# Convolution output one tile later, key copies ahead of statistics, normalisation two tiles deep, and key SiLU and gates in the last key batch

## The edit

Nothing that is computed changes; steps are put in another order. In the slots `conv_out` of a tile is emitted behind the `conv_in` of the next tile (`late_out`). In the key part ACT's copy of the PSUM tile (`conv_y`) is a step of its own, ahead of that slot's `norm`. The scaling of a tile follows its statistics two tiles later instead of one, and there are five x buffers, the fifth taken from an output buffer; the first four turns are spread between the norms. The gates, the keys' SiLU of batches 0 to 2, two squares and the first half of the key norm go into the slots of batch 3, and `k_stage` keeps the rest. The load of most constants is issued later. `merge_a` of a unit goes ahead of `merge_b` of the one before, and two lanes may start at an earlier slot.

```diff
@@ -132,7 +132,7 @@
 
     p_off = top - NS * 24 * 128 * 4
     S_ = Map(p_off)
-    X = [S_.new([128, D]) for _ in range(4)]
+    X = [S_.new([128, D]) for _ in range(4)] + O[2:3]
     XN = [S_.new([128, D]) for _ in range(2)] + O[0:2]
     wm, modn = [S_.new([128, 4, 512])], S_.new([128, 2, D])
     wm.append(S_.new([128, 4, 512]))
@@ -259,12 +259,14 @@
 
     def norm(n):
         step("norm", n=n)
-        if 4 <= n + 3 < 16:
+        if 5 <= n + 3 < 16:
             step("load_x", n=n + 3)
 
-    def batch_in(b):
+    def turn_x(b):
         for n in range(4 * b, 4 * b + 4):
             step("turn_x", n=n)
+
+    def mods(b):
         for k in range(4):
             step("mod", b=b, k=k)
 
@@ -292,27 +294,70 @@
             step("load_w", j=j + 2)
         return h
 
+    pairs = {"n": 0, "free": [("a_mod", 16), ("a_mod", 16)]}
+
+    def take():
+        p = pairs["n"] % 2
+        pairs["n"] += 1
+        return p, pairs["free"][p]
+
+    def pfree(p, tok):
+        pairs["free"][p] = tok
+
+    def k2_sum(half):
+        p, free = take()
+        step("k2", half=half, bank=4 + 2 * p, free=free)
+        pfree(p, ("a_k2c", half + 1))
+
+    def k_side(m):
+        if m == 0:
+            step("table", set="silu_and_others")
+            step("k_silu", b=0)
+            step("k_silu", b=1)
+        elif m == 1:
+            step("k2_square", g=0)
+            step("k2_square", g=1)
+        elif m == 2:
+            step("table", set="natural_log_exp_and_others")
+            p, free = take()
+            step("gates", p=p, free=free)
+            pfree(p, ("v_gates", 1))
+            step("table", set="silu_and_others")
+        else:
+            step("k_silu", b=2)
+            k2_sum(0)
+
     norm(0)
     norm(1)
     step("mod_row", r=0, bank=0)
     norm(2)
-    hw = [split_w(0), split_w(1)]
+    step("turn_x", n=0)
     norm(3)
+    step("turn_x", n=1)
     step("mod_row", r=1, bank=1)
     norm(4)
+    step("turn_x", n=2)
+    norm(5)
+    step("turn_x", n=3)
+    hw = [split_w(0)]
     for r in (0, 1):
         step("mod_turn", r=r, n=r, dst=r, bank=r)
         release(r, tick("v_turn"))
-    batch_in(0)
+    mods(0)
+    hw.append(split_w(1))
+    norm(6)
+    norm(7)
     hw += [split_w(2), split_w(3)]
-    for n in range(5, 9):
-        norm(n)
+    norm(8)
+    norm(9)
+    step("load_cst")
     ahead = [project(hw[0], 0, 1)]
     tap = 0
     for b in range(4):
         for m in range(4):
             if m == 0 and b < 3:
-                batch_in(b + 1)
+                turn_x(b + 1)
+                mods(b + 1)
             if (b, m) == (3, 0):
                 wh["free"][0] = ahead[-1][1]
                 nxt = split_w(4)
@@ -320,16 +365,20 @@
                 nb = b + (m == 3)
                 ahead.append(project(hw[(m + 1) % 4], nb, (m + 1) % 4 + 1))
             i, t = ahead.pop(0)
+            if m:
+                step("conv_y", j=m - 1, bank=i, done=t, tap=tap)
+                tick("a_conv")
+            if b < 2:
+                norm(4 * b + 10 + m)
             if m == 0:
                 step("ab", b=b, bank=i, done=t)
                 release(i, tick("v_ab"))
             else:
                 step("conv", j=m - 1, bank=i, done=t, b=b, tap=tap)
                 tap += 1
-                tick("a_conv")
                 release(i, tick("v_tap", 3))
-            if b < 2:
-                norm(4 * b + 9 + m)
+            if b == 3:
+                k_side(m)
         if b == 1:
             step("load_mod", r=2)
             step("load_mod", r=3)
@@ -338,38 +387,14 @@
...
     def k_stage():
-        p, free = take()
-        step("gates", p=p, free=free)
-        pfree(p, ("v_gates", 1))
-        step("table", set="silu_and_others")
-        for b in range(4):
-            step("k_silu", b=b)
-            if b == 1:
-                step("k2_square", g=0)
-                step("k2_square", g=1)
+        step("k_silu", b=3)
         step("k2_square", g=2)
+        step("k2_square", g=3)
         yield
         yield
+        k2_sum(1)
         yield
-        for half in range(2):
-            p, free = take()
-            step("k2", half=half, bank=4 + 2 * p, free=free)
-            pfree(p, ("a_k2c", half + 1))
-            if half == 0:
-                step("k2_square", g=3)
-                yield
-            yield
         p, free = take()
         step("k2_turn", bank=4 + 2 * p, free=free)
         pfree(p, ("v_k2", 4))
@@ -453,18 +478,18 @@
 
     def merge(s):
         for w in range(5):
+            if w < 4:
+                p, free = take()
+                step("merge_a", u=4 * s + w, p=p, free=free)
+                pfree(p, tick("a_mg", 2))
             if w:
                 p, free = take()
                 step("merge_b", u=4 * s + w - 1, p=p, free=free)
                 pfree(p, tick("v_mg", 2))
-            if w < 4:
-                p, free = take()
-                step("merge_a", u=4 * s + w, p=p, free=free)
-                pfree(p, tick("a_mg", 2))
             yield
 
-    lanes = [[(0, 1, k_stage()), (4, 2, inverse_1(0)), (4, 2, inverse_1(1)), (6, 2, inverse_1(2)),
-              (8, 2, inverse_1(3)), (0, 2, merge(0), "inverse", 1), (0, 2, merge(1)), (0, 2, merge(2)),
+    lanes = [[(0, 1, k_stage()), (4, 2, inverse_1(0)), (4, 2, inverse_1(1)), (4, 2, inverse_1(2)),
+              (4, 2, inverse_1(3)), (0, 2, merge(0), "inverse", 1), (0, 2, merge(1)), (0, 2, merge(2)),
               (0, 2, merge(3))],
              [(0, 3, inverse_2(), "kk", 16)],
              [(0, 1, late_mods())]]
@@ -501,6 +526,16 @@
         step("store_u", o=o, act=t_act, tile=tile, b=b)
         o_free[o] = tick(f"d_scrU{o}", 16)
         stored[(tile, b)] = o_free[o]
+
+    late_out = []
+
+    def put_out():
+        while late_out:
+            y, tap_, tile, b = late_out.pop()
+            o = os_["n"] % 3
+            os_["n"] += 1
+            step("conv_out", y=y, o=o, tap=tap_, free=o_free.get(o))
+            tail_of(o, tick("a_cout"), tile, b)
 
     wn = 5
     ahead = [project(nxt, 0, wn)]
@@ -521,25 +556,26 @@
             i, t = ahead.pop(0)
             if slot == 0:
                 side(0)
-            o = os_["n"] % 3
-            os_["n"] += 1
             if tile >= 9:
+                put_out()
+                o = os_["n"] % 3
+                os_["n"] += 1
                 step("gate", bank=i, done=t, o=o, free=o_free.get(o))
                 a = tick("a_gate")
                 release(i, a)
+                tail_of(o, a, tile, b)
             else:
                 y = ys["n"] % 2
                 step("conv_in", j=3 + tile, bank=i, done=t, y=y, n=ys["n"], tap=tap)
                 tick("a_conv")
+                put_out()
                 for k in range(3):
                     step("conv_tap", j=3 + tile, bank=i, y=y, tap=tap, d=k)
                 left[1] = min(left[1], 2)
                 tap += 1
                 release(i, tick("v_tap", 3))
-                step("conv_out", y=y, o=o, tap=tap, free=o_free.get(o))
-                a = tick("a_cout")
                 ys["n"] += 1
-            tail_of(o, a, tile, b)
+                late_out.append((y, tap, tile, b))
             if (n, b) == (14, 2):
                 p_end = count["proj"]
                 step("load_u", u=0)
@@ -817,9 +853,9 @@
     def sync(e):
         def load_x(n):
             u = order[n]
-            if n >= 4:
-                e.wait_ge(sem("v_xn"), n - 3)
-            e.dma_start(X[n % 4][:, :], x[u % 4, (u // 4) * 128:(u // 4) * 128 + 128, :]).then_inc(sem(f"d_x{n % 4}"), 16)
+            if n >= 5:
+                e.wait_ge(sem("v_xn"), n - 4)
+            e.dma_start(X[n % 5][:, :], x[u % 4, (u // 4) * 128:(u // 4) * 128 + 128, :]).then_inc(sem(f"d_x{n % 5}"), 16)
 
         def load_mod(r):
             i = MODS[r]
@@ -845,11 +881,13 @@
                 load_x(2)
                 load_x(3)
                 load_w(0)
+                load_x(4)
                 load_w(1)
                 e.dma_start(cwt[:, :, :], cw).then_inc(sem("d_small"), 16)
                 e.dma_start(nwt[:, :], nw).then_inc(sem("d_small"), 16)
                 e.dma_start(dtbt[:, :], dtb).then_inc(sem("d_small"), 16)
                 e.dma_start(nexpA[:, :], alog).then_inc(sem("d_small"), 16)
+            elif kind == "load_cst":
                 e.dma_start(cs[:, 128:NX], cst[:, 128:NX]).then_inc(sem("d_cst"), 16)
             elif kind == "load_x":
                 load_x(st["n"])
@@ -1338,13 +1376,13 @@
                     e.wait_ge(*at_least(st["free"]))
                 e.wait_ge(sem(f"d_w{j % 2}"), 16 * (j // 2 + 1))
                 act(WH[h][:, :, :], Wraw[j % 2][:, :, :], ACT.Copy).then_inc(sem("a_whi"), 1)
-            elif kind in ("conv", "conv_in"):
-                j, b = st["j"], st.get("b")
+            elif kind in ("conv_y", "conv_in"):
+                j = st["j"]
                 tap_ = st["tap"]
                 if st["tap"] == 0:
                     e.wait_ge(sem("d_small"), 64)
```

(41 more changed lines are left out.)

## What the kernel has to compute

```python
def attn(hidden, Wq, Wk, Wv, Wa, Wb, Wg, Wo, conv_wq, conv_wk, conv_wv, A_log, dt_bias, norm_weight):
    q = short_conv(hidden @ Wq, conv_wq).reshape(b, t, 6, 64)     # 4 taps, then SiLU
    k = short_conv(hidden @ Wk, conv_wk).reshape(b, t, 6, 64)
    v = short_conv(hidden @ Wv, conv_wv).reshape(b, t, 6, 128)
    beta = sigmoid(hidden @ Wb)
    g = -exp(A_log) * softplus(hidden @ Wa + dt_bias)
    o = gated_delta_rule(q, k, v, g, beta)        # recurrence over t
    gate = (hidden @ Wg).reshape(b, t, 6, 128)
    o = o * rsqrt(mean(o * o, -1) + EPS) * norm_weight * silu(gate)
    return o.reshape(b, t, 768) @ Wo

mod = (silu(c) @ wmod).reshape(4, 6, 1, 512)
sa, ca, ga, sb, cb, gb = (mod[:, i] for i in range(6))   # ga, gb also kept away from 0
h = layernorm(x) * (1 + ca) + sa                          # x: (4, 512, 512) float32
x = x + ga * attn(h, ...)
h = layernorm(x) * (1 + cb) + sb
x = x + gb * ffn(h, w_gate, w_up, w_down)                 # hidden size 2048
```

## Where the time went without the edit

| what | value |
|---|---|
| time, median of 3 runs | 1212.74 us (1211.46 to 1213.43) |
| the profiled execution: own time / span | 1211.25 us / 1209.5 us |
| busy share: PE, DVE, ACT, POOL | 90%, 51%, 31%, 17% |
| mean granted TensorE clock | 0.949 |
| PE busy, 0 to 20 / 20 to 40 / 60 to 80 us | 7.90 / 13.07 / 14.52 us |
| PE busy, 80 to 100 / 100 to 120 / 120 to 140 us | 20.00 / 9.76 / 17.14 us |
| granted clock, 100 to 120 / 120 to 140 us | 0.80 / 0.77 |
| PE busy, 450 to 600 us | 150.00 us |

### Its profile

One profiled execution on the slowest core, in us unless ns is written; L12 is line 12 of the kernel. 1 busy time (PEld: TensorE's weight loads), 2 busy tenths in 40 slices (PEclk: granted clock), 3 DMA queues, 4 the chain that ended last, 5 costly groups with the idle time before them and its releaser, 6 DMA issues. The chain is left out here.

```text
span 1209.5 us, 18627 instructions
## 1 busy us (share of the span) xinstructions
PE 1084.8 (90%) x7396; PEld 876.5 (72%) x7396; DVE 617.9 (51%) x991; ACT 369.5 (31%) x668; POOL 204.7 (17%) x169
## 2 busy tenths in 40 slices
PE   4786989999678799999977899999999999999996
PEld 3564556776466688888854678888888888888885
DVE  3654443799665357767744343433334433334356
ACT  4345347423333433333314421212111122112110
POOL 1132021000100645545521300000000000000023
PEclk9788899999988799999997899999999999999998
DMA  5310423533642735566542210100000010101024
GB/s 205 91 67 17 140 49 80 161 96 96 147 81 65 164 85 127 119 161 163 124 118 54 95 53 1 53 1 30 23 27 27 1 53 1 53 1 61 1 79 165
DMA packets 147350, 94.72 MB, mean 78 GB/s; under 512 B 93376, under 2 KB 124352, under 8 KB 147136
## 3 DMA queue, kind: packets, MB, share of 16 engines
q1 hardware_dynamic: 147264, 93.53, 28.7%
HBM read 62.05 MB, written 31.46 MB: 77 GB/s over the span
## 5 line engine op out<-in xcount | busy, mean ns | idle before, releaser
L988 PE MATMUL ps<-t,t 128*128 128x512 f32 (+9 forms) x6528 | 1022.9, 340 | 76.3 <-DVE t L1602 15.4
L988 PEld LDWEIGHTS ps<-t,t 128*128 128x128 f32 (+5 forms) x6528 | 811.6, 170 | 267.2 <-issue 55.6
L1561 DVE TENSOR_TENSOR t<-ps,t 128x512 f32<-128x512 f32 (+4 forms) x306 | 209.3, 701 | 272.0 <-PE ps L988 256.5
L1293 ACT ACTIVATE t<-t 128x512 fp32r<-128x512 f32 (+10 forms) x330 | 185.2, 577 | 407.8 <-DVE t L1561 202.3
L1561 DVE TENSOR_TENSOR t<-t,t 128x512 fp32r<-128x512 f32 (+14 forms) x206 | 158.5, 773 | 133.8 <-ACT t L1293 125.7
L1293 ACT ACTIVATE t<-ps 128x512 f32<-128x512 f32 (+4 forms) x193 | 107.9, 566 | 331.7 <-PE ps L988 324.0
L2068 POOL TENSOR_TENSOR t<-t,t 128x512 f32<-128x512 f32 x15 | 19.5, 1301 | 473.8 <-DVE t L1561 470.1
L1653 DVE SCALAR_TENSOR_TENSOR t<-ps,t,t 128x511 f32<-128x511 f32 (+2 forms) x108 | 80.7, 747 | 35.2 <-ACT t L1293 32.4
L996 PE MATMUL ps<-t,t 128*128 128x128 f32 (+1 forms) x388 | 65.5, 309 | 36.5 <-DVE t L1566 18.1
L996 PEld LDWEIGHTS ps<-t,t 128*128 128x128 f32 (+1 forms) x388 | 50.5, 160 | 49.4 <-issue 20.2
L1293 ACT ACTIVATE t<-ps,t 128x512 f32<-128x512 f32 (+2 forms) x96 | 56.7, 618 | 16.6 <-PE ps L988 8.8
(11 more groups left out here) (50 smaller groups left out, 236.3 us busy)
## 6 DMA issues: line engine op xcount, KB each, us to landing
scrU<-t SPq DMA_DIRECT2D x60, 256.0 KB, 2.4
t<-in_wf SPq DMA_DIRECT2D x16, 768.0 KB, 4.3
t<-scrU SPq DMA_DIRECT2D x32, 288.0 KB, 4.9
t<-in_wmod SPq DMA_DIRECT2D x6, 1024.0 KB, 6.6
t<-scrU SPq DMA_DIRECT2D x32, 192.0 KB, 3.3
t<-in_W SPq DMA_DIRECT2D x19, 256.0 KB, 2.8
t<-in_x SPq DMA_DIRECT2D x16, 256.0 KB, 3.3
t<-in_x SPq DMA_DIRECT2D x32, 128.0 KB, 2.8
```

Source lines behind the costliest of these rows:

```text
L988: return e.matmul(o, l, r_, start=start, stop=stop, skip_group_check=True)
L1293: return e.activation(o, i, f, **kw)
L1561: return e.tensor_tensor(o, a, b, op)
```

## Timing with the edit

The edit saved 3.8% of the run time.

The changed kernel takes 1166.06 us (median of 4 runs, 1164.48 to 1168.10) against 1212.10 us before (4 runs, 1210.63 to 1213.43). The ratio is 0.9621 with a 95% interval of 0.9602 to 0.9641: 46.0 us, or 3.8%, faster. The profiled execution took 1166.17 us, with a span of 1164.4 us.

What follows compares the result with a forecast made beforehand. TensorE's waits in the first 400 us were the only time to gain, with DVE bounding the middle. Terms 10 + 2 + 8 - 1 + 2 + 5 + 4 + 2 = 32 us, cut to 27 off 1212.7: 1186 us, range 1174 to 1200.

Steps and rivals of the forecast that it cites:

- The step that failed: Last slots: the new order of merge_a and merge_b was counted as nothing.
- The discount: Whole sum: 32 us cut to 27, since DVE bounds the middle and two gains can meet the same wait.
- Key batches: Key part: two batches of 20 us should take about 15, 10 us; earlier turns of batch 0 add about 2 us.
- the earlier turns of batch 0: Start of the key part: issuing these turns earlier was to give about 2 us.
- The ring of DVE and ACT: Key tiles: DVE waits 1.17 of 4.76 us for ACT's PSUM copy; without that, 3.6 us a tile remain.
- Gates and key SiLU: Behind the keys: 8 us of TensorE's 13.11 us wait should go; gates' table loads may cost 1 us in batch 3.
- The ring in the slots: Slots: copy, taps and SiLU follow one another; taking SiLU out gives 5 us at the end, 4 us in earlier slots.
- The middle: Around 260 to 280 us: DVE is busy 19.41 of 20 us with taps and inverse, so hardly 2 us come.
- The clock: TensorE: fewer holes should keep the clock up, 2 us.
- The way to the other side: Batch 3 and slots: gates' chain holds ACT, shifted inverse meets fuller DVE slots, about 1217 us; chance of slower 0.06.

## Afterwards

### Why the prediction was right in its direction and wrong in its size

The kernel became 46.0 us faster (1212.1 to 1166.1 us). The forecast was 1186 us, 27 us faster, with 1174 us as the lower bound. The gain has no single source. Nearly all of it comes from four reorderings of nearly equal worth, each measured by putting it back alone in the changed kernel: 12.0 us for the gates and the keys' SiLU, 10.6 us for copy and scaling together, 10.5 us for the SiLU of the slots, 10.3 us for the order of the merges. That is 43.4 of the 46.0 us, each known to a few us. All four do the same thing: they let an in-order engine do what is ready before what has to wait.

**The step that failed** is "the new order of the merges I count as nothing". It is worth 10.3 us. In the last 12 slots TensorE waited 8.3 us for DVE's transposes before and 0.4 us after, and with the order of the merges put back alone it waited 10.9 us for them. With the merge order put back the kernel took 1176.3 us, inside the forecast range; one of its four runs took 1169.3 us, so the 10.3 us are known to a few us only. The reason for the miss was a misreading of merged rows of the timeline: a row "32x32 x168" names the form of its first matmul alone; this one, 9.90 us long, holds two whole projections of 128x512. The slots therefore do not end at 324 us, as was said ahead of the prediction, with the merges behind them; they run to 391.6 us, where the last of the 60 stores is issued, and the merges lie inside the last nine. Twelve slots that took 76.7 us, with 32.6 us of projections in them (12 at 2.72 us) and 20.8 us of idle TensorE, were never looked at as a stage.

**The discount** of 5 us, for gains that meet the same wait and for DVE as the bound in the middle, stood for no loss that the runs show. The terms summed to 32 us, and the parts measured one by one come to 43.4 us. Gains meet the same wait inside one part only: the copy first and the scaling two tiles deep cost 2.6 and 3.6 us when undone singly and 10.6 us when undone together.

**Key batches, 12 us forecast: 10 for DVE going round with ACT, 2 for the earlier turns of batch 0.** The ring of DVE and ACT was read rightly. A key tile went from 4.76 to 3.48 us, both waits of 4.11 us went, and the trace has 13.8 us at the last key projections; 10.6 us were measured for the two causes named. The two batches of 20 us, for which about 15 was forecast, took 14.6 and 12.7 us. The waits are only part of it: of the 13.6 us gained behind the first batch 9.6 are waits, and 4.0 are the same products at a granted clock of 1.00 instead of 0.89. The 2 us for the earlier turns are not there in the trace: the first projection of the second batch ended at 52.37 us before and at 52.12 after, and the turns up to there waited 3.7 us for scaled tiles before and 6.8 us after. In three kernels that differ from the changed one only in something later the same projection ended at 50.8, 52.4 and 53.2 us, and in the two with the scaling one tile behind at 49.3 and 49.8 us. So a gain of 2 us here can't be told from scatter, and whether the two-tile depth costs the first batch something stays open.

**Gates and key SiLU, 8 minus 1 us forecast, 12.0 measured.** TensorE's wait behind the keys went from 13.11 to 4.30 us, which is the 8 us. The 1 us charged for the gates' table loads in batch 3 is not there: TensorE shows no hole in that batch, the 4.0 us that a projection there takes longer are products that stood behind the keys before. What the forecast left out is what comes behind the wait. With this part put back, two more waits for DVE, of 2.8 and 2.4 us, stand in the first 24 slots, and the inverse and the merges start later. The clock adds little: TensorE was busy for 1.7 us longer over the same 1128 matmuls. The shift of the inverse was not undone by itself.

**The ring in the slots, 9 us forecast, 10.5 measured.** ACT's copy, DVE's taps and ACT's SiLU did follow one another. But the row at the end of the slots showed the hole of 0.64 us and not that the projection itself was longer, 3.01 us against 2.72 when the next follows without a hole; each of those slots gained 0.93 us. With the SiLU put back only two or three slots show the step, and half of the loss lies in the last 12 slots, where the first merge waits 7.47 us instead of 3.69 and the waits for ACT come to 8.6 us instead of 3.1. The size was near, the place only half right.

**The middle, 2 us forecast.** That DVE bounds it was right, it is busy for 19.45 of 20 us there as before. The 2 us did not come: counting the 76 projections of keys and slots from 0, the 20 behind number 39 took 62.1 us before and 62.7 after. The next four, at the end of the taps, gained 3.6 us.

**The clock, 2 us forecast, was mis-sized.** Up to the last projection the mean granted clock went from 0.91 to 0.96. TensorE's busy time fell by 10.5 us for the same 7396 matmuls. An estimated 3.3 us of this are the clock in the key batches alone, where it rose from 0.89 to 1.00: TensorE had been busy for 6.6 us at the lower level there. With copy and scaling both put back the clock was 0.89 again in that stretch, and the same products took 5.0 us longer. The rest of the 10.5 us, part of it the overlap just told, was not split. The Trainium skill, TensorE: Matmul & The Clock Gate, section Wait — 56ns, not 53.3ns?, gives 426.7 ns from start to start of back-to-back matmuls of 512 columns at the low clock and 215.7 ns at the high one. The trace before agrees for the low one, with a median of 427 ns over 63 pairs of such matmuls; at the high one it has 227 ns, 2.72 us for 12, so this kernel's products are 5% slower than that.

The way to the other side, that the gates' chain would hold ACT in batch 3 and the inverse meet fuller slots, did not happen: ACT needed 6.0 us from the first table load at 86.05 us to the next key copy at 92.01 us, and TensorE worked on through it. The Trainium skill, ScalarE: Activation LUTs, section What ACT_TABLE_LOAD costs, counts about 2.66 us for a switch, 1283 ns of load and 1380 ns of drain. The load of 1.28 us agrees; the drain does not show here, as the load begins 0.02 us after the activation before it ends and the next one starts 0.01 us behind the load (90.43 + 0.27, 90.72 + 1.28, 92.01 us), so the measured cost is 1.28 us.

### What to carry to other kernels

Where engines walk one list in order, look in every stage for a step that waits and has something ready behind it; each such swap here was worth about 10 us, and in different stages they added up to within a few us. Count also what comes behind a wait: of the 13.6 us gained in the key batches, 4.0 were TensorE's own products, which ran faster once the holes between them were gone. Before counting a stage as worth nothing, split its merged rows by form and set its length against the work in it: the last 12 slots held 20.8 us of idle TensorE. A hole between products costs more than its idle time, for the next product no longer overlaps the one before, and two changes that open the same ring must be undone together before either is called useless.

### What the runs showed of the hardware that was not expected

Twelve matmuls of 128x512 on 128 rows took 2.72 us when the next group followed at once and 3.01 us when it did not, so that 0.64 us of idle time made a group 0.93 us longer. Behind the wait of 13.1 us, which ended at 122.9 us, TensorE's granted clock averaged 0.77 from 120 to 140 us, so that it was at its lower level of 1.2 GHz for nearly half of that time; behind the wait of 4.3 us, which ended at 103.1 us, it was at 0.83 from 100 to 120 us and at 1.00 from 120 to 140 us. The runs of one and the same kernel lay up to 10 us apart (1207.54 to 1217.22 us for the kernel before, 1169.28 to 1177.19 us with the merge order put back), so that the parts of 2 to 3 us can't be told from nothing with certainty.
